# Post-norm attention and gated network in float32: where the splits, checks and combinations of the first blocks are made

## What was changed

- For the first two operands of the first pair (`p == 0 and u < 2`), VectorE makes the rounded copy too, in `lo`, all in the second gating stage; it has a semaphore of its own (`hi_early`), and the count of ScalarE's copies (`n_hi`) starts after them.
- The check of a raw unit (`whole`) reads all four quarters instead of two; the check of the combinations (`sums`) reads three of them and `beside` instead of four and `beside`.
- The checks stand in another order on ScalarE (`BIT_ORDER`), and the combinations of units 2 to 4 stand earlier on GpSimd: unit 2 ahead of the second block's inverse deviation, unit 4 ahead of the first activation differences.
- The first checks of the hidden weights are summed on TensorE after tile 8 of the second gating stage instead of 12, and read out after gate 4 instead of 6; those of the second layer are summed before the last group of the seventh product instead of the third, and read out ahead of the fourth `add_third` instead of the second.
- The second block's first norm is applied after gate 4 instead of 2, and the store of unit 4 is issued earlier.

```diff
--- before.py
+++ after.py
@@ -34,9 +34,9 @@
 NU = 2 * KH
 BITS = 3 * KH
 
-BIT_ORDER = [("whole", 0), ("whole", 1), ("sums", 0), ("sums", 1), *[("w12", i) for i in range(4)],
-             ("whole", 2), ("whole", 3), ("sums", 2), ("sums", 3), ("whole", 4), ("whole", 5), ("sums", 4),
-             ("whole", 6), ("whole", 7), ("sums", 5), ("sums", 6), ("sums", 7), ("w3", 0), ("w3", 1)]
+BIT_ORDER = [("whole", 0), ("sums", 0), ("whole", 1), ("sums", 1), *[("w12", i) for i in range(4)],
+             ("whole", 2), ("whole", 3), ("sums", 2), ("sums", 3), ("whole", 4), ("sums", 4), ("whole", 5), ("whole", 6),
+             ("whole", 7), ("sums", 5), ("sums", 6), ("sums", 7), ("w3", 0), ("w3", 1)]
 
 
 def n_bits(what, i):
@@ -174,7 +174,7 @@
         trhi_done, trlo_done = sem("trhi_done"), sem("trlo_done")
 
         l1_tile, silu_done, h_made = sem("l1_tile"), sem("silu_done"), sem("h_made")
-        t_done, hi_done, lo_done = sem("t_done"), sem("hi_done"), sem("lo_done")
+        t_done, hi_done, hi_early, lo_done = sem("t_done"), sem("hi_done"), sem("hi_early"), sem("lo_done")
         prod, cp_done, add_done, gelu_done = sem("prod"), sem("cp_done"), sem("add_done"), sem("gelu_done")
         w3a, w3c, w3b, w3_used = sem("w3a"), sem("w3c"), sem("w3b"), sem("w3_used")
 
@@ -199,6 +199,10 @@
 
         def n_split(p, u, c):
             return KH * (USES * p + u) + c + 1
+
+        def n_hi(p, u, c):
+
+            return n_split(p, u, c) - 2 * KH
 
         def n_t(L, i):
             return 16 * L + i + 1
@@ -337,6 +341,7 @@
             store_unit(3)
             load_ring(2)
             load_unit(6)
+            store_unit(4)
             load_unit(7)
             relay_hidden(1)
             load_x(2, 2)
@@ -348,8 +353,6 @@
                 load_ring(g + 3)
                 if p > 0:
                     store_block(2 * p - 2)
-                if p == 0:
-                    store_unit(4)
                 load_ring(g + 4)
                 if p > 0:
                     store_block(2 * p - 1)
@@ -470,19 +473,17 @@
             combine(0)
             combine(1)
             inverse_deviation_tilewise(0)
+            combine(2)
             inverse_deviation(0, 1)
-            pool.wait_ge(norm_done[0], 1)
-            combine(2)
             combine(3)
+            combine(4)
             for p in range(NP):
                 differences(p, 0)
                 if p > 0:
                     inverse_deviation(1, 2 * p)
-                else:
-                    combine(KH)
                 further_differences(p, 0)
                 if p == 0:
-                    for i in range(KH + 1, NU):
+                    for i in range(5, NU):
                         combine(i)
                 differences(p, 1)
                 if p < NP - 1:
@@ -501,22 +502,19 @@
                 if taken[0]:
                     act.wait_ge(bits_done, taken[0])
                 taken[0] += 1
-                n = math.prod(src.shape[1:])
-                dst = junk[:, 0:n] if len(src.shape) == 2 else junk[:, 0:n].rearrange("p (a n) -> p a n", a=src.shape[1])
-                nc.scalar.activation(dst, src, ACT.Copy, accum_out=lowf[:, s, col:col + 1]).then_inc(bits_done, 1)
+                nc.scalar.activation(junk[:, 0:src.shape[1]], src, ACT.Copy, accum_out=lowf[:, s, col:col + 1]).then_inc(bits_done, 1)
 
             def bits_of_w12(i):
                 act.wait_ge(w12_in[i // EC], 16)
                 bits(low_halves(w12[:, i * WCH:(i + 1) * WCH]), 0, i)
 
             def bits_of_whole(i):
-
                 act.wait_ge(unit_in[i], 16)
-                bits(unit[i][:, 0:3:2, :].bitcast(u16).rearrange("p a (n two) -> p a n two", two=2)[:, :, :, 0], 1 + i // KH, 3 * (i % KH))
+                bits(low_halves(unit[i][:, :, :].rearrange("p a n -> p (a n)")), 1 + i // KH, 3 * (i % KH))
 
             def bits_of_sums(i):
                 act.wait_ge(combos_made, i + 1)
-                bits(low_halves(unit[i][:, :, :].rearrange("p a n -> p (a n)")), 1 + i // KH, 3 * (i % KH) + 1)
+                bits(low_halves(unit[i][:, 0:3, :].rearrange("p a n -> p (a n)")), 1 + i // KH, 3 * (i % KH) + 1)
                 bits(low_halves(beside[i][:, :]), 1 + i // KH, 3 * (i % KH) + 2)
 
             def bits_of_w3(h):
@@ -593,7 +591,6 @@
                     act.wait_ge(unit_out[3], UNIT_STORED)
                 if i == 2 and L == 0:
                     act.wait_ge(unit_out[4], UNIT_STORED)
-                    act.wait_ge(bits_done, n_bits("sums", 4))
                 if i == 2 and L % 2 == 0 and L > 0:
                     act.wait_ge(sum_done[1], L)
                 nc.scalar.copy(U[:, 1 if i == 2 else 0, j, :], ps[:, B + j, :]).then_inc(cp_done, 1)
@@ -639,18 +636,16 @@
                 for j in range(KH):
                     gelu(p, l, 0, j)
                     hi(p, u0 + 3, j)
-                if L == 0:
-                    bits_of_sums(4)
-                    bits_of_whole(6)
                 for j in range(KH):
                     copy_out(L, 1, j)
                     hi(p, u0 + 4, j)
                 if L == 0:
-                    bits_of_whole(7)
+                    bits_of_whole(6)
                 for j in range(KH):
                     copy_out(L, 2, j)
                     hi(p, u0 + 5, j)
                 if L == 0:
+                    bits_of_whole(7)
                     bits_of_sums(5)
                 if more:
                     for i in range(2):
@@ -661,15 +656,15 @@
                 for j in range(KH):
                     gelu(p, l, 1, j)
                     hi(p, u0 + 6, j)
-                if L == 0:
-                    bits_of_sums(6)
-                    bits_of_sums(7)
                 if L == 1:
                     for h in range(2):
                         bits_of_w3(h)
                 for j in range(KH):
                     gelu(p, l, 2, j)
                     hi(p, u0 + 7, j)
+                if L == 0:
+                    bits_of_sums(6)
+                    bits_of_sums(7)
                 if l == 1 and not more:
                     for c in range(KH):
                         hi(p, u0 + 8, c)
@@ -685,8 +680,8 @@
             act.wait_ge(made, 6)
             nc.scalar.activation(rstd[1][:, 0, 0:1], ones[:, :], ACT.Silu)
             bits_of_whole(0)
+            bits_of_sums(0)
             bits_of_whole(1)
-            bits_of_sums(0)
             hi_of_q(0, 6)
             hi_of_q(1, 7)
             bits_of_sums(1)
@@ -700,20 +695,18 @@
                     bits_of_whole(2)
                 if j == 2:
                     bits_of_whole(3)
+                if j == 5:
+                    bits_of_sums(2)
                 if j == 6:
                     hi_of_transposed(1, 6)
-                if j >= KH:
-                    hi(0, 0, j - KH)
             for j in range(HC):
                 silu(1, j, A)
                 if j == 0:
-                    bits_of_sums(2)
-                if j < KH:
-                    hi(0, 1, j)
-                if j == 4:
                     bits_of_sums(3)
-                if j == 6:
+                if j == 2:
                     bits_of_whole(4)
+                if j == 7:
+                    bits_of_sums(4)
             for p in range(NP):
                 hidden(p, 0)
                 hidden(p, 1)
@@ -803,7 +796,13 @@
 
             def lo(p, u, c):
                 r = R[slot_of(p, u)]
-                dve.wait_ge(hi_done, n_split(p, u, c))
+                if p == 0 and u < 2:
+                    chunks = KH * u + c + 1
+                    dve.wait_ge(h_made, chunks)
+                    nc.vector.tensor_copy(r[:, 0, c, :], quarter[operand_home(p, u)][:, c, :]).then_inc(hi_early, 1)
+                    dve.wait_ge(hi_early, chunks)
+                else:
+                    dve.wait_ge(hi_done, n_hi(p, u, c))
                 nc.vector.tensor_tensor(r[:, 1, c, :], quarter[operand_home(p, u)][:, c, :], r[:, 0, c, :].bitcast(f32),
                                         ALU.subtract).then_inc(lo_done, 1)
 
@@ -873,7 +872,7 @@
                     for c in range(KH):
                         lo(p, u0 + 9, c)
                 for j in range(KH + 1):
-                    if L == 0 and j == 1:
+                    if L == 0 and j == KH - 1:
                         flag_out(2)
                     if j < KH:
                         add_third(L, j)
@@ -942,19 +941,14 @@
                 gate(0, 0, j, A)
                 if j == 0:
                     stats(0, 1, 1)
-                if j == 2:
+                if j == 4:
                     normalise(0, 1, 1)
-                if j > KH:
-                    lo(0, 0, j - KH - 1)
                 if j == 7:
                     lo_of_transposed(1, 6)
             for j in range(HC):
                 gate(0, 1, j, A)
-                if j == 0:
-                    lo(0, 0, KH - 1)
-                elif j <= KH:
-                    lo(0, 1, j - 1)
-                if j == 6:
+                lo(0, j // KH, j % KH)
```

(5 more changed lines are left out.)

## What the kernel has to compute

```python
x = layernorm(x + attention(x, wq, wk, wv, wo))          # energy = K^T V, out = Q energy wo
h = silu((x @ w1.T) * s1) * ((x @ w2.T) * s2)            # 256 -> 1024
h = gelu((h @ h1.T) * s3)                                # 1024 -> 1024, exact gelu
h = gelu((h @ h2.T) * s4)                                # 1024 -> 1024
x = layernorm(x + (h @ w3.T) * s5)                       # 1024 -> 256
```

## The kernel as it stood

| what | value |
|---|---|
| time, median of 3 | 685.8 us |
| profiled execution: time / span | 685.8 us / 684.0 us |
| PE busy | 652.7 us (95%) |
| DVE busy | 473.7 us (69%) |
| ACT busy | 396.1 us (58%) |
| POOL busy | 269.5 us (39%) |
| PE on the chain that ended last | 78% |

### Its profile

The page is one execution under the profiler, slowest core; times in us unless marked ns, Lnnn a source line. Parts: engine busy times, 40 slices in busy tenths (PEclk is TensorE's granted clock), DMA queues, the critical chain, the costliest instruction groups (busy, mean ns, idle before and its releaser), DMA issues.

```text
span 684.0 us, 9189 instructions
## 1 busy us (share of the span) xinstructions
PE 652.7 (95%) x3197; PEld 540.7 (79%) x3198; DVE 473.7 (69%) x718; ACT 396.1 (58%) x669; POOL 269.5 (39%) x214
## 2 busy tenths in 40 slices
PE   8978799989999999999999999999999999999992
PEld 7656587878879888688888888688888888888892
DVE  1365457588655898388856799388856799488467
ACT  1366569856764457465854456565755366656660
POOL 1527699169000366049100267039200267077002
PEclk9999999999999999999999999999999999999997
DMA  8997898934440025633440015633340005444101
GB/s 316 410 402 275 301 353 259 333 150 147 146 143 1 0 54 197 242 124 124 129 173 6 1 27 198 252 139 123 124 156 29 1 12 193 165 152 156 63 1 63
DMA packets 24087, 105.02 MB, mean 154 GB/s; under 512 B 2192, under 2 KB 3280, under 8 KB 16208
## 3 DMA queue, kind: packets, MB, share of 16 engines
q1 hardware_dynamic: 24032, 104.29, 43.3%
HBM read 89.60 MB, written 22.02 MB: 163 GB/s over the span
## 4 chain that ended last, share of the span: by engine, by line
PE 78%; DVE 10%; DMA 7%; issue 3%; ACT 1%; SPq 0%; POOL 0%; POOLq 0%; DVEq 0%; ACTq 0%
PE ps L1139 51%; PE ps L1084 16%; PE ps L1196 7%; DVE R L807 4%; DMA xr<-in_xT 2%; DMA w_dram<-in_w2T 2%; DMA w<-w_dram 1%; DVE xr L791 1%; PE ps L1004 1%; PE ps L988 1%; PE ps L1040 1%; DVE quarter L801 1%; DMA out<-xr 1%; PE ps L1026 1%; DVE st L780 1%
## 5 line engine op out<-in xcount | busy, mean ns | idle before, releaser
L1139 PE MATMUL ps<-R,ring 128*128 128x512 f32 x1792 | 414.1, 392 | 4.7 <-issue 4.7
L1139 PEld LDWEIGHTS ps<-R,ring 128*128 128x128 f32 x1792 | 337.7, 189 | 76.6 <-issue 6.6
L807 DVE TENSOR_TENSOR R<-quarter,R 128x512 fp32r<-128x512 f32 x288 | 255.3, 908 | 89.0 <-ACT R L583 88.7
L583 ACT CAST R<-quarter 128x512 fp32r<-128x512 f32 x288 | 175.3, 615 | 26.5 <-POOL quarter L468 10.0
L1084 PE MATMUL ps<-x1T,w 128*128 128x512 f32 x512 | 122.1, 398 | 4.3 <-DVE x1T L751 3.8
L1084 PEld LDWEIGHTS ps<-x1T,w 128*128 128x128 f32 x512 | 97.7, 192 | 26.9 <-issue 2.7
L629 ACT ACTIVATE quarter<-U,sc 128x512 f32<-128x512 f32 x96 | 69.4, 723 | 74.4 <-DVE U L826 32.1
L421 POOL TENSOR_TENSOR ve<-mv,eps 128x4 f32<-128x4 f32 x14 | 5.4, 388 | 235.6 <-DVE mv L784 235.6
L446 POOL TENSOR_TENSOR quarter<-quarter,quarter 128x512 f32<-128x512 f32 x32 | 49.4, 1544 | 118.8 <-ACT quarter L629 109.7
L549 ACT ACTIVATE sg<-ps,sc 128x512 f32<-128x512 f32 x64 | 44.1, 690 | 72.4 <-PE ps L1084 72.2
L599 ACT COPY U<-ps 128x512 f32<-128x512 f32 x96 | 56.3, 586 | 43.1 <-PE ps L1139 43.0
(11 more groups left out here) (66 smaller groups left out, 325.7 us busy)
## 6 DMA issues: line engine op xcount, KB each, us to landing
ring<-combos SPq DMA_DIRECT2D x56, 1024.0 KB, 4.9
combos<-unit SPq DMA_DIRECT2D x8, 1024.0 KB, 8.5
xr<-in_xT SPq DMA_DIRECT2D x13, 512.0 KB, 6.6
unit<-in_h1T SPq DMA_DIRECT2D x4, 1024.0 KB, 11.7
xr<-in_x_rows SPq DMA_DIRECT2D x8, 512.0 KB, 8.0
unit<-in_h2T SPq DMA_DIRECT2D x4, 1024.0 KB, 9.5
out<-xr SPq DMA_DIRECT2D x7, 512.0 KB, 3.0
w<-w_dram SPq DMA_DIRECT2D x3, 1024.0 KB, 8.2
```

The costliest lines, as they stand in the source:

```text
L583: nc.scalar.copy(R[slot_of(p, u)][:, 0, c, :], quarter[operand_home(p, u)][:, c, :]).then_inc(hi_done, 1)
L807: nc.vector.tensor_tensor(r[:, 1, c, :], quarter[operand_home(p, u)][:, c, :], r[:, 0, c, :].bitcast(f32), ALU.subtract).then_inc(lo_done, 1)
L1139: last = nc.tensor.matmul(ps[:, bank + j, :], w, view(R[slot_of(p, u)][:, part, k, :]), start=n in (0, 1, 5) and k == 0 and part == 0, sto ...
```

## Measured

New time over old: 1.0120, so slower.

The changed kernel takes 693.7 us (median of four runs, 693.3 to 694.4) against 685.7 us: a ratio of 1.0120, 95% interval 1.0100 to 1.0142. One of the four executions of the kernel before took 819.4 us, a slow one that the ratio leaves out. It is slower by 8 us, and the forecast of 686.2 us (682.5 to 690.5) missed.

What follows compares the result with a forecast made beforehand. TensorE was taken to bound the kernel; terms of -0.7, -1.9, -0.5, +1 and +2.5 us summed to +0.4 us, with 686.2 us (no change) likeliest and a range of 682.5 to 690.5.

Steps and rivals of the forecast that it cites:

- its holes near the branches are what the change can reach: TensorE is almost always busy; the change can reach only its holes near the two flag branches.
- nothing behind the second product group moves: Nothing after the second hidden product group is touched, so some 480 us stay as they are.
- The first stage gets 0.7 us shorter: First gating stage: one low half (0.68 us) leaves the transposed operand's path, ScalarE's new count gives part back: about -0.7 us.
- VectorE needs 2.1 to 2.6 us a chunk in the second stage: Second gating stage: gate 0.75 us, cast at most 0.68, low half 0.68 to 1.18, where TensorE needs 1.81 us.
- the last gate is 1 to 2 us late, +1 us: End of the second gating stage: VectorE's last gate comes 1 to 2 us late, adding about 1 us.
- The 1.18 us: Time assumed for a VectorE low half with GpSimd busy, against 0.68 us with it quiet.
- The hole before the first hidden product isn't the flag's: The 3.87 us "issue" hole before the first hidden product starts after the flag was ready (79.19 plus 0.14 us).
- an earlier flag saves at most half a microsecond: First branch: reading the first flag earlier saves at most half a microsecond, entered as -0.5 us.
- The wait for the residual adds goes (-1.9 us): Near the second flag: counts of units 6 and 7 move behind the GELUs, adds end earlier, TensorE's wait goes: -1.9 us.
- the later second flag leaves TensorE bare for 2 to 4 us: Second flag, read out about when TensorE ends its products, leaves the branch bare for 2 to 4 us: about +2.5 us.
- The clock drops behind each hole either way: Behind each hole the clock drops to 0.50 or 0.58 with or without the change, so that cost stays.
- The strongest way to slower, 694 us: VectorE's lag reaches TensorE through four banks, both branches stand bare 4 to 5 us with slow clocks: 694 us.

## Review

### Why the prediction was wrong

The main cause of the 8.2 us (0.0120 of 685.7) is that two pieces of VectorE's work on TensorE's path to the first hidden product were put beside GpSimd's instructions, which lengthen them: the second block's norm, and the casts and low halves of the second gating stage. With GpSimd made to wait for the norm again and the eight casts back on ScalarE, the changed kernel took 0.9991 (0.9973 to 1.0009) of the time before, against 1.0120 with neither. Each alone takes back a part: the norm's wait gives 1.0074, the casts' return 1.0069.

- *TensorE bounds the kernel, its holes near the branches are what the change can reach, and nothing behind the second product group moves.* The last part held: the loss is 7.9 us at 200 us and 7.7 at the end. The part on the holes failed. The largest new one, 5.03 us, opened far ahead of both branches, at the second block's transposes.
- *The first stage gets 0.7 us shorter, as a low half leaves the path of the transposed operand.* This step failed, for it looked at the wrong wait. The operand's wait did fall by 0.72 us (2.32 to 1.60), but the transposes ahead of it started 3.85 us later, and the stage behind it 5.6 us later. The prediction gave no price to the dropped wait of GpSimd for the norm. With GpSimd's combinations beside it, the norm's four instructions took 1.36 to 1.42 us each instead of 0.41, and TensorE waited; with that wait put back they took 0.41 again and the stage started 6.2 us sooner. The kernel before without that wait had a norm as long and no loss in the time (0.9986), though TensorE waited 2.04 us for the gate behind the norm: there the norm started at 49.0 us instead of 54.6 and was done when the transposes came, and TensorE's first gating stage ran at full clock, where it had 0.74 from 44 to 50 us in the kernel before. So the overlap and the late place were needed together.
- *VectorE needs 2.1 to 2.6 us a chunk in the second stage, and the last gate is 1 to 2 us late, +1 us.* The mechanism was right, its size off. Beside a busy GpSimd a chunk took 3.13 us (2.84 to 3.37 in five of the eight): 0.74 for the gate, 0.85 for the cast, where at most 0.68 was allowed with no row of such a cast, and 1.66 for the low half, not 1.18. The last gate ended 22.6 us after the stage's start, against 17.6 before. With GpSimd quiet a chunk with its cast took 1.73 us, less than TensorE's 1.81. With the casts on ScalarE gates came 1.70 us apart beside a busy GpSimd, and the time fell by 5.7 us where GpSimd waited for the norm, by 3.5 where it didn't. With unit 4 combined late again and the casts left on VectorE it fell by 3.6 us, so the early unit 4 is a part of this cost. The 1.18 us came from a phase with one such instruction at a time; its length is what was left of GpSimd's instruction plus 0.55 us. A cast in front ends just after a GpSimd instruction, the next one gets in, and the low half has nearly all of it to wait for.
- *The hole before the first hidden product isn't the flag's; an earlier flag saves at most half a microsecond.* That the hole isn't the flag's held. The flag was ready at 84.81 us, 6.7 us ahead of the first product, which started 0.05 us after the last gate. Where the gates were on time (casts on ScalarE, GpSimd waiting for the norm), the flag was ready at 75.40 us, before TensorE's last gating matmul ended at 77.92, and a hole of 3.62 us stood all the same. What the earlier flag saves by itself no run takes apart; in the changed kernel it saved nothing, as the gate came last.
- *The wait for the residual adds goes (-1.9 us), and the later second flag leaves TensorE bare for 2 to 4 us.* Both held: 1.89 us went and 2.74 us came. With the flag early again, the casts on ScalarE and GpSimd waiting for the norm, the kernel was 2.1 us faster than without the early flag (0.9961 against 0.9991); TensorE then waited 1.31 us for ScalarE's counts instead.
- *The clock drops behind each hole either way.* Behind the two branches it did (0.50 at 91.4 us, 0.62 at 153 us), but the prediction had no price for the hole that it missed: 16 matmuls behind it took 5.55 instead of 3.9 us.
- *The strongest way to slower, 694 us, is VectorE's lag through the four banks and both branches bare for 4 to 5 us.* The time came out there, and the lag did reach TensorE (0.83 and 1.27 us within the stage, 4.71 at its end). But the branches didn't supply the rest; the norm did, so that the number agrees is luck.

The granted clock behind these holes in the changed kernel (from:to, us, busy, PEclk, DMA share, GB/s); in the kernel before it was 0.50 from 85 to 88 us and 0.58 from 142 to 146 us:

```profile
60.00:62.00 2.00, 1.87 (x9) 0.50 1.03 409
62.00:67.00 5.00, 5.00 (x17) 0.68 0.99 339
...
91.40:95.00 3.60, 3.54 (x8) 0.50 0.97 315
...
153.00:157.00 4.00, 3.91 (x11) 0.62 0.97 406
```

Which VectorE instructions grew agrees with a rule of the Trainium skill (SBUF — State Buffer, Who interferes with whom). It says that VectorE and GpSimd share one pair of SBUF ports, held for a whole instruction, and that a copy, cast or tensor_scalar in a two-port mode takes it, as does the second input of a tensor_tensor that reads SBUF twice, while an instruction with at most one SBUF input, outside those modes, doesn't. By that rule the trace agrees: the norm (0.41 to 1.42 us), casts (0.41 to 0.85) and low halves (0.69 to 1.66) grew, the gates, one of whose two input tensors is in PSUM, stayed at 0.74.

### What to carry to other kernels

A wait between two engines with no data between them may be there to keep them apart: before it is dropped, look at what the other engine does in that stretch, and whether anyone waits for it. Price an instruction moved to VectorE by rows in which GpSimd is as busy as it will be there, and with as many such instructions in a row: the gate-to-gate distance says more than the sum of single durations. An earlier flag is worth something only if the flag was what came last, and a later one needs the branch's own time in front of the next work.

### What the runs showed of the hardware

- A VectorE low half (a tensor_tensor, 0.68 us alone) that began beside a GpSimd tensor_tensor ended 0.54 to 0.57 us after it, and a cast (0.41 us alone) 0.28 to 0.29 us after it, throughout the second gating stages of the changed kernel and its variants. So how much longer it gets depends on how much of GpSimd's instruction is left: with the casts on ScalarE a low half beside GpSimd took 0.70 to 1.13 us in that stage, and with unit 4 combined late one took 1.82 us at 87.90 us, where GpSimd's instruction had begun at 87.89.
- Two in a row beside a GpSimd that is never idle paid 0.44 and 0.97 us (cast 0.41 to 0.85, low half 0.69 to 1.66).
- The hole at the first branch was 2.90, 3.62 and 4.73 us in three kernels in which the flag was ready before the last gating matmul ended, the first hidden product starting 2.05, 2.32 and 3.87 us after the last gate. In two others with the flag as early and the casts on VectorE the last gate was late, and the product followed it by 0.05 us in one (unit 4 late, a hole of 4.61 us) and by 1.64 in the other (unit 4 early, 6.27 us). What sets the hole's length is open. At the second branch of the changed kernel the first matmul came 1.04 us after the flag (152.05 to 153.09). The Trainium skill (Runtime: NRT & Kernel Launch, Instruction fetch mechanics) says that a taken branch out of the prefetched pages makes the engine wait for a fetch by DMA; no run here takes such a fetch apart.
- The same hole at the second flag, 1.89 us, was followed by a stretch at a granted clock of 0.58 in the kernel before (142 to 146 us), and by 1.00 in the kernel that differs by one wait of GpSimd. The stretch of the latter:

```profile
137.00:142.00 5.00, 4.07 (x18) 1.00 0.02 3
```

What makes the difference is open.
